# Four graph layers on one core: products with the adjacency moving, layer 1 in one turn, and a gather over three semaphores

## The chip, the cores and the metric

One core of one Trainium2 chip. The time is the device time of one execution of the program in microseconds (us). Its engines are TensorE (PE; PEld is its weight loads), VectorE (DVE), ScalarE (ACT), GpSimd (POOL) and SyncE (SP), each with a queue of its own that runs in program order; semaphores join them.

## The reference, cut to what matters

16 batches (B), 1024 nodes (N), 64 features (C). The adjacency is 0/1 with about four neighbours a node. `nodemask` is all ones.

```python
def gcn(h, adj, W):                       # layer 0
    a = adj + I; d = rowsum(a) ** -0.5
    return relu((d[:, None] * a * d[None, :]) @ (h @ W))
def powers(h, adj, W, b):                 # layer 1, DEPTH = 3
    g = adj + I; d = 1 / (sqrt(rowsum(g)) + 1e-7); g = g * d[:, None] * d[None, :]
    return concat([h, g @ h, g @ g @ h, g @ g @ g @ h]) @ W.T + b
def quantiles(h, adj, mask, W1, b1, W2, b2):   # layer 2
    # drop some neighbours of nodes with more than 10; per feature, sort the neighbours' values and
    # take a weighted sum of the 0.25, 0.5 and 0.75 quantiles (interpolated)
    out = h + agg(h, dropped(adj + I))
    return (relu(out @ W1 + b1) @ W2 + b2) * mask
def last(h, adj, W, b): return adj @ (h @ W) + b   # layer 3
for layer in (gcn, powers, quantiles, last):       # pre-norm, residual
    x = x + layer(relu(layernorm(x)), adj, ...)
```

## The kernel before, in words

A batch is 8 tiles (T) of 128 nodes. The adjacency is loaded tile by tile through two float32 buffers (`load_adjacency` on SP), cast to float16 by ACT (`cast`, which also sums the degrees), and transposed by PE (`transpose_adjacency`), so that `adj_t` holds it turned, in bfloat16. A product with it (`product`, L596) is exact because the float32 operand is split by DVE into three bfloat16 parts (`split`, two subtractions): for each of 8 x 8 blocks the adjacency block is the weights and three parts of 64 columns move, 192 matmuls. The diagonal blocks come from `loop_diag` (`add_loops`), which has the self loops added.

Layer 1 is computed from the inside out: all four products h @ W_i come first (`lin1.i`, four groups on PE, copied by ACT into `g_l1`), and then three products with the adjacency follow, each with a scaling and an addition of the next part (`propagate`).

Layer 2 needs, for each node, the rows of its neighbours. PE and DVE make keys and DVE's MAX8 picks up to eight neighbours for each node of a tile (`row_list`, L1160), with wide rows (8 or more neighbours) handled in two further columns (`wide_drops`, `wide_lists`). `row_numbers` turns the lists into row numbers and raises `rows_listed`. POOL then issues 72 indirect transfers for the batch (`gather`, L403), each fetching one row of 256 bytes for each of 128 nodes from a table in HBM that SP has stored (`store_h2`), into `slots`. DVE sorts the slots by a network (`sort_1` at L979 and L980, `sort_2` to `sort_6` and the merges by `compare` at L971 and L972), weighs and sums them, and PE does the two dense layers (`hidden_rows`, `mlp`).

The program is written out by hand as turns. In a turn each engine does, in its own fixed order, a piece of work for several batches at once. The roles are n (the next batch: its loads and casts), b (layer 0 and the first part of layer 1), p (rest of layer 1, lists, and the start of the gather), c (the sort and the sum of layer 2) and d (the dense end of layer 2, layer 3 and the store), for batches i+1, i, i-1, i-2 and i-3. There are 20 turns. `TR`, `KEY`, `MISC`, `PROD`, `FEAT` and `NORM` number the uses of PSUM banks and of semaphores in the order of the turns, and the waits are made from these numbers.

In a turn DVE's order is: norms and lists of p, `row_numbers(p)`, then the wait for the gather of c (L979 follows it), sorts of c between steps of b, and last `propagate(b, 1)` and `wide_drops(b)`. `gather(p)` on POOL begins when `row_numbers(p)` is done, and it is the turn after in which this batch is c. POOL does nothing else after the start. The transfers of a gather raise two semaphores in turn (LANES = 2), and ahead of each second transfer POOL waits until all earlier ones on the first semaphore have landed:

```python
one = gathered[par][issued[0] % LANES]
if issued[0] % LANES == 0:
    at_least(pool, one, (issued[0] // LANES) * 16)
```

## Time and profile before

| | |
|---|---|
| time, median of 3 runs | 2492.29 us (2474.55 to 2503.77) |
| profiled execution | 2465.37 us, span 2463.5 us |
| PE, PEld busy | 1519.5 us (62%), 1193.8 us (48%) |
| DVE busy | 1664.1 us (68%) |
| ACT busy | 469.8 us (19%) |
| POOL busy | 1345.4 us (55%) |
| PE instructions | 20741 matmuls, each with a weight load |
| granted PE clock, mean | 0.705 of full speed |
| chain that ended last | DVE 31%, DMA 24%, PE 18%, issue 12%, POOL 6% |

The span is the time from the first instruction to the last. Busy time is the share in which an engine had an instruction in it; an engine can be idle because it waits for another, and then its share says little. The granted clock is at one of two levels at any time, 1.2 or 2.4 GHz, and the mean is over the span. The chain goes back from the last instruction to whatever released each step. In a row, "L403" is line 403 of the kernel, `out<-in` its tiles, and the bracket is the idle time ahead of it with what ended it.

### The profile page before, as it was taken

The numbers are of one execution on the slowest core, as the hardware profiler recorded it, in microseconds if no ns is written. First come the engines' busy times: TensorE is split into PE (matmuls) and PEld (weight loads), VectorE is DVE, ScalarE is ACT, GpSimd is POOL, SyncE is SP. The second block draws the span as 40 slices with busy tenths as digits, with TensorE's granted clock in tenths as the row PEclk, the third lists the DMA queues.
The fourth block names the chain that finished last, engine by engine and source line by source line (L and its number), as shares of the span: only waits on it lengthen the run. The fifth ranks groups of instructions, "written<-read, shape, count | busy, mean of one in ns | idle before, by whom it ended". The sixth has DMA issues, their size and how long they took to land.

```text
span 2463.5 us, 48127 instructions
## 1 busy us (share of the span) xinstructions
PE 1519.5 (62%) x20741; PEld 1193.8 (48%) x20741; DVE 1664.1 (68%) x2491; ACT 469.8 (19%) x868; POOL 1345.4 (55%) x1190
## 2 busy tenths in 40 slices
PE   2666567575676767566765756667675767664404
PEld 2555346464554646455554545446554545544303
DVE  1544777869477686948777695777868586867444
ACT  3230221203022120302122030211213130110000
POOL 1036665656646665655566565564656556666630
PEclk9776767676686667677686867767776777766555
DMA  3232232313123231313223131231323131211110
GB/s 98 70 80 30 44 71 31 86 23 94 22 42 70 32 87 22 94 21 68 46 41 77 22 94 21 51 66 27 87 29 90 24 76 21 27 21 27 20 16 5
DMA packets 106544, 121.61 MB, mean 49 GB/s; under 512 B 71326, under 2 KB 71454, under 8 KB 106270
## 3 DMA queue, kind: packets, MB, share of 16 engines
q0 software_dynamic: 36864, 37.82, 13.4%
q1 hardware_dynamic: 69406, 79.95, 10.8%
q8 instruction: 194, 3.18, 0.5%
q14 instruction: 80, 0.66, 0.1%
HBM read 109.23 MB, written 8.45 MB: 48 GB/s over the span
## 4 chain that ended last, share of the span: by engine, by line
DVE 31%; DMA 24%; PE 18%; issue 12%; POOL 6%; another core or an unknown queue 5%; ACT 3%; DVEq 1%; POOLq 0%; ACTq 0%; SPq 0%
DMA slots<-h_rows,row_no 23%; PE ps_prod L596 7%; POOL slots L403 6%; DVE slots L972 4%; PE ps_misc L583 3%; DVE lists L1160 2%; DVE slots L971 2%; PE ps_misc L815 2%; PE ps_tr L575 1%; DVE slots L980 1%; PE ps_misc L768 1%; ACT h_t L439 1%; DVE slots L1052 1%; DVE xc L952 1%
## 5 line engine op out<-in xcount | busy, mean ns | idle before, releaser
L403 POOL DMA_INDIRECT slots<-h_rows,row_no x1152 | 1334.9, 1159 | 1024.3 <-DMA slots<-h_rows,row_no 535.6
L596 PE MATMUL ps_prod<-mid,adj_t 128*128 128x64 bf16 x3584 | 484.1, 212 | 39.2 <-issue 38.4
L596 PE MATMUL ps_prod<-low,adj_t 128*128 128x64 bf16 x3584 | 482.7, 211 | 39.1 <-issue 38.1
L596 PEld LDWEIGHTS ps_prod<-mid,adj_t 128*128 128x128 bf16 x3584 | 379.6, 110 | 57.2 <-issue 56.1
L596 PEld LDWEIGHTS ps_prod<-low,adj_t 128*128 128x128 bf16 x3584 | 379.4, 110 | 44.8 <-issue 44.0
L596 PE MATMUL ps_prod<-y,adj_t 128*128 128x64 bf16 x2688 | 346.9, 207 | 24.8 <-issue 24.0
L596 PEld LDWEIGHTS ps_prod<-y,adj_t 128*128 128x128 bf16 x2688 | 275.6, 107 | 34.2 <-issue 33.0
L1160 DVE MAX8 lists<-ps_key 128x8 f16<-128x1024 f32 x128 | 157.8, 1233 | 58.5 <-PE ps_key L667 30.8
L575 PE MATMUL ps_tr<-ident_f,h 128*64 128x128 f32 x256 | 59.5, 413 | 212.5 <-DVEq L1317 184.6
L439 ACT ACTIVATE adj_t<-ps_tr 128x1024 bf16<-128x1024 f16 x128 | 122.6, 1025 | 265.1 <-PE ps_tr L564 264.5
L815 PE MATMUL ps_misc<-w_l_sb,h_t 65*128 65x256 f32 x256 | 132.8, 673 | 61.5 <-ACT g_l L473 49.6
L439 ACT ACTIVATE h_t<-ps_tr 64x512 f32<-64x512 f32 x128 | 72.6, 586 | 513.6 <-PE ps_tr L575 474.6
L460 ACT ACTIVATE adj_n<-adj_f 128x1024 f16<-128x1024 f32 x128 | 134.6, 1053 | 147.2 <-PE ps_key L631 92.6
L971 DVE TENSOR_TENSOR slots<-slots 128x1280 f32<-128x1280 f32 (+2 forms) x80 | 151.4, 1892 | 8.0 <-DVE select L1108 0.5
L1218 DVE TENSOR_TENSOR y<-ps_prod,scales 128x512 f32<-128x512 f32 x32 | 22.1, 692 | 198.7 <-remote 124.9
L972 DVE TENSOR_TENSOR slots<-slots 128x1280 f32<-128x1280 f32 (+2 forms) x80 | 150.8, 1885 | 0.0
L575 PEld LDWEIGHTS ps_tr<-ident_f,h 128*64 128x64 f32 x256 | 40.9, 170 | 221.9 <-issue 215.1
L596 PE MATMUL ps_prod<-g_l,adj_t 128*128 128x64 bf16 x896 | 138.7, 224 | 12.6 <-issue 12.3
L453 ACT ACTIVATE stat<-stat,eps_col 128x8 f32<-128x8 f32 x64 | 19.2, 299 | 608.8 <-DVEq L955 423.9
L583 PE MATMUL ps_misc<-w_l_sb,h_t 64*128 64x64 f32 x512 | 99.8, 373 | 53.4 <-ACT h_t L439 53.4
L815 PEld LDWEIGHTS ps_misc<-w_l_sb,h_t 65*128 65x128 f32 x256 | 75.1, 324 | 114.9 <-ACT g_l L473 83.4
L583 PEld LDWEIGHTS ps_misc<-w_l_sb,h_t 64*128 64x128 f32 x512 | 94.3, 281 | 65.2 <-ACT h_t L439 65.2
(211 smaller groups left out, 3630.9 us busy)
## 6 DMA issues: line engine op xcount, KB each, us to landing
adj_f<-in_adj SPq DMA_DIRECT2D x128, 512.0 KB
slots<-h_rows,row_no POOLq DMA_INDIRECT x1152
x<-in_x SPq DMA_DIRECT2D x16, 256.0 KB
h_rows<-h SPq DMA_DIRECT2D x16, 256.0 KB
out<-x SPq DMA_DIRECT2D x16, 256.0 KB
y<-in_L_gnn_W SPq DMA_DIRECT2D x1, 64.0 KB
w_sb<-in_L_gnn_W SPq DMA_DIRECT2D x2, 32.0 KB
h_rows<-zeros SPq DMA_DIRECT2D x2, 32.0 KB, 1.5
```

Of the source, the lines that this page charges most:

```text
L403: pool.indirect_dma_start(out=slots[:, slot_of(par, s), t * C:(t + 1) * C], out_offset=None, in_=table[par][:, :], in_offset=bass.Indirect ...
L439: act.activation(dst, view, ACT.Copy, scale=scale).then_inc(tr_free, 1)
L460: act.activation(adj_n[:, t * N:(t + 1) * N], adj_f[:, k % RING, :], ACT.Copy, accum_out=deg[:, t:t + 1]).then_inc(cast_done, 1)
L575: last = nc.tensor.transpose(tr_bank(f"{name}.{i}", g)[0:C, t * P:(t + 1) * P], src[:, tt * C:(tt + 1) * C], ident_f[:, :])
L583: last = nc.tensor.matmul(ps_misc[:, t * C:(t + 1) * C], h_t[0:C, t * P:(t + 1) * P], w_sb[:, :], start=True, stop=True)
L596: last = nc.tensor.matmul(ps_prod[:, t * C:(t + 1) * C], block_t, part(j), start=(j == 0 and k == 0), stop=(j == T - 1 and k == 2))
L768: last = nc.tensor.matmul(ps_misc[:, t * C:(t + 1) * C], hid_t[:, t * P:(t + 1) * P], w2_sb[:, :], start=False, stop=(t == T - 1))
L815: last = nc.tensor.matmul(ps_misc[:, t * 4 * C:(t + 1) * 4 * C], h_t[:, tt * P:(tt + 1) * P], w_l1_sb[:, :], start=True, stop=True)
L952: step(v.scalar_tensor_tensor(tiles(xc), over_c(s_sum), -1.0 / C, tiles(src), ALU.mult, ALU.add))
L971: st.done(v.tensor_tensor(low_to, first, second, ALU.min))
L972: step(v.tensor_tensor(high_to, first, second, ALU.max))
L1160: step(v.max(out=lists[:, t * SLOTS:(t + 1) * SLOTS], in_=read_key(f"row{t}", g)))
```

## The change

The roles p and b become one: layer 1, the lists and the start of the gather are all done in turn b, c is batch i-1 and d is i-2, and there are 19 turns. In a product the parts are now the weights and the adjacency moves: a pair (value and first rest, 128 columns side by side in `y_mid`) and the low part against 512 columns of `adj_t`, 32 matmuls, with the result lying turned in a `ps_tr` bank (`turned_half`). ACT copies it to `columns_t`, and eight float32 matmuls turn it back, multiplying by the layer's weights (`turned_back`) or, in layer 1, by a double identity; self loops come as a product with the identity (`loop_rows`, or `loops=True`). Layer 1's own parts are put into the same bank ahead of the products by `own_weights`, so `g_l1`, `layer1_parts`, `own_part`, `layer1_in`, `layer0_in`, `add_loops` and the additions of `g_l1` go. Layers 0 and 3 multiply by the adjacency first and by the weights after. The gather raises three semaphores in turn and waits ahead of each transfer for the earlier ones of its own semaphore. `adj_t` and `select_t` have two buffers in place of three. On ACT the casts of the next batch lie between its copies: tile 0 and 1 beside norm1, tiles 2 to 5 ahead of the first half of v1, 6 and 7 around its second half; the copies of v2, agg, v3 and h3 follow. Core of the diff ("..." also stands for removed lines of the old order; the definitions of `n`, `p` and the renamed buffers are left out):

```diff
-    LANES = 2
+    LANES = 3
...
-    for i in range(-1, B + 3):
+    for i in range(-1, B + 2):
         turns.append({role: (i + ahead if 0 <= i + ahead < B else None)
-                      for role, ahead in (("n", 1), ("b", 0), ("p", -1), ("c", -2), ("d", -3))})
...
+                      for role, ahead in (("n", 1), ("b", 0), ("c", -1), ("d", -2))})
...
                 if n is not None:
+                    load_x(n)
                     load_adjacency(n, range(RING))
                 if n == 0:
                     sp.wait_ge(const_pool, 1)
                     settle(sp)
                     for i in range(2):
                         sp.dma_start(table[i][N:ROWS, :], zeros[:, :]).then_inc(zero_rows, 16)
-                if p is not None:
-                    store_h2(p)
                 if d is not None:
                     store_result(d)
                 if n is not None:
-                    load_x(n)
                     load_adjacency(n, range(RING, T))
+                if b is not None:
+                    store_h2(b)
...
                     one = gathered[par][issued[0] % LANES]
-                    if issued[0] % LANES == 0:
-                        at_least(pool, one, (issued[0] // LANES) * 16)
+                    at_least(pool, one, (issued[0] // LANES) * 16)
...
             for turn in turns:
-                if turn["p"] is not None:
-                    gather(turn["p"])
+                if turn["b"] is not None:
+                    gather(turn["b"])
...
+            def own_weights(name, g, part):
+                for i in range(2):
+                    tr_turn(f"{name}.{i}", g)
+                    nc.tensor.matmul(tr_bank(f"{name}.{i}", g)[:, :], w_l1_sb[:, part, :],
+                                     h1_t[:, i * HALF:(i + 1) * HALF], start=True, stop=False)
+
+            def turned_half(name, g, i, pair_of, low_of, begun=False, loops=False):
+                dst = tr_bank(f"{name}.{i}", g)
+                if i == 0:
+                    pe.wait_ge(parts_ready, PARTS[name, g] + 1)
+                tr_turn(f"{name}.{i}", g)
+                settle(pe)
+                for j in range(T):
+                    cols = slice(j * N + i * HALF, j * N + (i + 1) * HALF)
+                    if j > 0:
+                        nc.tensor.matmul(dst[0:C, :], low_of[:, j * C:(j + 1) * C], adj_t[g % 2][:, cols],
+                                         start=False, stop=False)
+                    last = nc.tensor.matmul(dst[:, :], top_halves(pair_of)[:, j, :], adj_t[g % 2][:, cols],
+                                            start=(j == 0 and not begun), stop=(j == T - 1))
+                    if j == 0:
+                        nc.tensor.matmul(dst[0:C, :], low_of[:, j * C:(j + 1) * C], adj_t[g % 2][:, cols],
+                                         start=False, stop=False)
+                        for t in range(T // 2 if loops else 0):
+                            cols, tt = slice(t * P, (t + 1) * P), i * (T // 2) + t
+                            nc.tensor.matmul(dst[:, cols], top_halves(pair_of)[:, tt, :], ident_b[:, :], start=False,
+                                             stop=False)
+                            nc.tensor.matmul(dst[0:C, cols], low_of[:, tt * C:(tt + 1) * C], ident_b[:, :],
+                                             start=False, stop=False)
+                last.then_inc(tr_full, 1)
+
+            def prod_turn(name, g):
                 at_least(pe, prod_free, PROD[name, g])
...
+
+            def turned_back(name, columns, g, weights, start):
+                for i in range(2):
+                    pe.wait_ge(tr_free, TR[f"{columns}.{i}", g] + 1)
+                    for t in range(i * (T // 2), (i + 1) * (T // 2)):
+                        last = nc.tensor.matmul(ps_prod[:, t * C:(t + 1) * C], columns_t[:, t * P:(t + 1) * P],
+                                                weights[:, :], start=start, stop=(start or t == T - 1))
                 last.then_inc(prod_full, 1)
 
...
+            def loop_rows(name, g):
+                prod_turn(name, g)
+                nc.tensor.matmul(ps_prod[:, :], ident_f[:, :], y, start=True, stop=False)
 
...
             for turn in turns:
...
+                b, c = [turn[role] for role in "bc"]
+                if b is not None:
+                    place_of(b)
+                    transpose_adjacency(b)
+                    pe.wait_ge(tr_free, TR[f"adj{T - 1}", b] + 1)
+                    for i in range(2):
+                        turned_half("h0", b, i, y_mid, low, loops=True)
+                    prod_turn("lin0", b)
+                    turned_back("lin0", "h0", b, w_l0_sb, True)
+                    pe.wait_ge(select_ready, b + 1)
+                    compact(b)
+                if c is not None:
+                    slow_pe(c)
+                if b is not None:
+                    wide_pairs(b)
+                    transpose_select(b)
+                    transpose_features("h1", b, lambda t: h_rows[:, t, :], C + 1)
+                    pe.wait_ge(tr_free, TR["h1.1", b] + 1)
+                    prod_turn("lin1", b)
                     for t in range(T):
...
+                        last = nc.tensor.matmul(ps_prod[:, t * C:(t + 1) * C], h1_t[:, t * P:(t + 1) * P],
+                                                w_l1_sb[:, DEPTH, 0:C], start=True, stop=True)
+                    last.then_inc(prod_full, 1)
+                    own_weights("v1", b, DEPTH - 1)
+                    for i in range(2):
+                        turned_half("v1", b, i, y_mid, low, begun=True)
+                    loop_rows("v1", b)
+                    turned_back("v1", "v1", b, both_ident, False)
+                if c is not None:
+                    spread_wide(c)
+                if b is not None:
+                    own_weights("v2", b, DEPTH - 2)
+                    for i in range(2):
+                        turned_half("v2", b, i, y_mid, low, begun=True)
+                    loop_rows("v2", b)
+                    turned_back("v2", "v2", b, both_ident, False)
+                if c is not None:
+                    transpose_features("agg", c, lambda t: agg[:, t, :], C)
+                if b is not None:
+                    own_weights("v3", b, DEPTH - 3)
+                if c is not None:
+                    hidden_rows(c, 0)
+                if b is not None:
+                    turned_half("v3", b, 0, y_mid, low, begun=True)
+                if c is not None:
+                    hidden_rows(c, 1)
+                if b is not None:
+                    turned_half("v3", b, 1, y_mid, low, begun=True)
+                    loop_rows("v3", b)
+                    pe.wait_ge(dropped_ready, b + 1)
+                    row_keys(b, 0)
+                    turned_back("v3", "v3", b, both_ident, False)
+                    row_keys(b, 1)
+                    cross_drops(b)
+                    row_keys(b, 2)
+                    count_over(b)
+                if c is not None:
+                    mlp_rows(c)
+                if b is not None:
+                    row_keys(b, 3)
+                    row_keys(b, 4)
+                if c is not None:
+                    for i in range(2):
+                        turned_half("h3", c, i, z_mid, low_z)
+                if b is not None:
+                    row_keys(b, 5)
+                    row_keys(b, 6)
+                if c is not None:
+                    prod_turn("lin3", c)
                     nc.tensor.matmul(ps_prod[:, :], ones[0:3, :],
                                      bias_rows[:, 1, :].unsqueeze(1).to_broadcast([3, T, C]), start=True, stop=False)
...
+            def split(value_and_rest, last):
+                value, rest = value_and_rest[:, :, 0:C], value_and_rest[:, :, C:2 * C]
+                tops = top_halves(value_and_rest)
+                step(v.tensor_tensor(rest, value, tops[:, :, 0:C], ALU.subtract))
+                step(v.tensor_tensor(tiles(last), rest, tops[:, :, C:2 * C], ALU.subtract))
                 dve.sem_inc(parts_ready, 1)
...
+                dve.sem_inc(prod_free, 1)
+                split(y_mid, low)
+
+            def layer1_out(g):
+                dve.wait_ge(prod_full, PROD["v3", g] + 1)
+                step(v.tensor_tensor(y, by_tile(ps_prod), over_c(d1[g % 2]), ALU.mult))
+                dve.sem_inc(prod_free, 1)
+                step(v.tensor_tensor(tiles(x[g % 4]), tiles(x[g % 4]), y, ALU.add))
+
+            def add_layer3(g):
+                dve.wait_ge(prod_full, PROD["lin3", g] + 1)
+                step(v.tensor_tensor(x[g % 4][:, :], x[g % 4][:, :], ps_prod[:, :], ALU.add))
+                dve.sem_inc(prod_free, 1)
+                dve.sem_inc(result_ready, 1)
+
+            def aggregate(g):
+                step(v.tensor_tensor(agg, agg, tiles(h2[g % 2]), ALU.add))
...
             for turn in turns:
...
+                n, b, c, d = [turn[role] for role in "nbcd"]
                 st.restart()
 
                 def row_lists(first, last):
...
+                    if b is not None:
                         for t in range(first, last):
...
+                            row_list(b, t)
+
+                if c is not None:
+                    weights(c)
+                if b is not None:
+                    select_wide(b)
                 if d is not None:
...
+                    add_layer3(d)
                 if c is not None:
                     for one in gathered[c % 2]:
                         dve.wait_ge(one, (c // 2 + 1) * GATHERS // LANES * 16)
                     dve.wait_ge(h2_in_slot, c + 1)
                     sort_1(c)
+                    st.wait()
+                    sort_2(c)
+                    sort_3(c)
+                if b is not None:
+                    layer0_out(b)
+                    norm_stats(x[b % 4], y)
+                if c is not None:
+                    sort_4(c)
+                if b is not None:
+                    norm_apply("norm1", b, h_rows[:, :, 0:C], s_root)
+                    dve.sem_inc(feat_ready, 1)
+                    wide_keys(b)
+                if c is not None:
+                    sort_5(c)
+                    sort_6(c)
                     slow_v(c)
                     st.wait()
...
                     merge_first(c)
                 if b is not None:
...
+                    propagate(b, "lin1")
                 if c is not None:
                     merge_rest(c)
                     wide_sum(c)
+                if n is not None:
+                    degrees(n)
+                if b is not None:
+                    propagate(b, "v1")
+                if c is not None:
                     narrow_weighing(c)
                     narrow_sum(c)
...
+                    aggregate(c)
+                if b is not None:
+                    propagate(b, "v2")
+                    widest(listed[:, :], key_w[:, :], key_left)
+                    wide_drops(b)
+                row_lists(0, 2)
+                if b is not None:
+                    layer1_out(b)
+                    wide_lists(b)
+                row_lists(2, 3)
+                if b is not None:
+                    flag_crowds(b)
+                if c is not None:
+                    add_mlp(c)
+                    norm_stats(x[c % 4], z)
+                row_lists(3, 4)
+                if c is not None:
+                    norm_apply("norm3", c, z)
+                    split(z_mid, low_z)
+                if b is not None:
+                    norm_stats(x[b % 4], tiles(h2[b % 2]))
+                row_lists(4, 5)
+                if b is not None:
+                    norm_apply("norm2", b, tiles(h2[b % 2]))
+                    dve.sem_inc(h2_ready, 1)
+                row_lists(5, 6)
                 if n is not None:
...
+                    dve.wait_ge(x_loaded, (n + 1) * 16)
+                    norm_stats(x[n % 4], y)
+                row_lists(6, 7)
+                if n is not None:
+                    norm_apply("norm0", n, y, d0[n % 2])
+                    split(y_mid, low)
+                row_lists(7, 8)
+                if b is not None:
+                    row_numbers(b)
```

## Rows read from the trace of the kernel before

**Rows 1.** Page, the costliest groups: busy us, mean ns | idle before, releaser; the gather.
```profile
L403 POOL DMA_INDIRECT slots<-h_rows,row_no x1152 | 1334.9, 1159 | 1024.3 <-DMA slots<-h_rows,row_no 535.6
```
**Rows 2.** DVE in order of time (start us, us long, [idle before, releaser]), one steady turn.
```profile
1126.79 0.20 DVE L1165 TENSOR_SCALAR row_no<-row_no_f 128x81 int32<-128x81 f32 x1
...
1267.35 2.83 DVE L979 TENSOR_TENSOR slots<-slots 128x2560 f32<-128x2560 f32 x1 [0.45 <-DMA slots<-h_rows,row_no]
```
**Rows 3.** POOL in order of time: the first gather's start, then a steady gather.
```profile
147.68 1.15 POOL L403 DMA_INDIRECT slots<-h_rows,row_no  x1 [134.01 <-DVEq L1166]
...
1127.86 3.02 POOL L403 DMA_INDIRECT slots<-h_rows,row_no  x1 [12.76 <-DVEq L1166]
...
1263.21 1.16 POOL L403 DMA_INDIRECT slots<-h_rows,row_no  x1 [0.30 <-issue]
1267.77 3.22 POOL L403 DMA_INDIRECT slots<-h_rows,row_no  x1 [3.40 <-DVEq L1166]
```
**Rows 4.** DVE in order of time: its waits for PE in that turn.
```profile
1205.18 0.69 DVE L1218 TENSOR_TENSOR y<-ps_prod,scales 128x512 f32<-128x512 f32 x1 [9.41 <-PE ps_prod L596]
...
1229.20 0.69 DVE L1251 TENSOR_TENSOR z<-ps_misc,mask 128x512 f32<-128x512 f32 x1 [3.76 <-PE ps_misc L768]
...
1244.31 0.69 DVE L1225 TENSOR_TENSOR y<-ps_prod,scales 128x512 f32<-128x512 f32 x1 [8.91 <-remote]
...
1256.93 1.23 DVE L1160 MAX8 lists<-ps_key 128x8 f16<-128x1024 f32 x1 [3.06 <-issue]
...
1261.30 0.69 DVE L1196 TENSOR_TENSOR y<-ps_misc,scales 128x512 f32<-128x512 f32 x1 [1.57 <-PE ps_misc L583]
```
**Rows 5.** DVE in order of time: steps of that turn by their starts.
```profile
1132.83 0.69 DVE L1288 TENSOR_TENSOR x<-x,ps_prod 128x512 f32<-128x512 f32 x1
...
1137.19 2.83 DVE L971 TENSOR_TENSOR slots<-slots 128x2560 f32<-128x2560 f32 x1
...
1143.10 1.22 DVE L1108 TENSOR_TENSOR select<-places,place 128x1024 bf16<-128x1024 f16 x1
...
1170.40 0.43 DVE L971 TENSOR_TENSOR xc<-merged 128x256 f32<-128x256 f32 x1
...
1178.91 4.03 DVE L1052 TENSOR_TENSOR slots<-slots,weight 128x1536 f32<-128x1536 f32 x3
...
1186.93 0.69 DVE L1209 TENSOR_TENSOR mid<-g_l 128x512 f32<-128x512 f32 x1
```
**Rows 6.** POOL in order of time: the end of the last gather.
```profile
2327.96 0.94 POOL L403 DMA_INDIRECT slots<-h_rows,row_no  x1 [0.49 <-DMA slots<-h_rows,row_no]
...
2370.73 0.94 POOL L403 DMA_INDIRECT slots<-h_rows,row_no  x1 [1.77 <-DMA slots<-h_rows,row_no]
2371.97 0.94 POOL L403 DMA_INDIRECT slots<-h_rows,row_no  x1 [0.31 <-issue]
```
**Rows 7.** DVE in order of time: the sort behind the last gather, the last addition.
```profile
2375.93 2.83 DVE L979 TENSOR_TENSOR slots<-slots 128x2560 f32<-128x2560 f32 x1 [48.67 <-DMA slots<-h_rows,row_no]
...
2459.64 0.69 DVE L1288 TENSOR_TENSOR x<-x,ps_prod 128x512 f32<-128x512 f32 x1 [8.71 <-PE ps_prod L795]
```
**Rows 8.** Groups by line on DVE: busy us, mean ns | idle before.
```profile
L1220 DVE TENSOR_TENSOR y<-y,g_l 128x512 f32<-128x512 f32 x32 | 22.2, 694 | 5.1 <-DVE y L1218 0.5
```
**Rows 9.** PE in order of time: one product's first and last matmul of 192, other forms.
```profile
57.28 3.62 PE L627 MATMUL ps_key<-adj_n,select 128*128 128x512 f16 x16
...
92.98 0.24 PE L596 MATMUL ps_prod<-g_l,loop_diag 128*128 128x64 bf16 x1 [2.56 <-DVEq L1211]
...
100.80 0.19 PE L596 MATMUL ps_prod<-low,loop_diag 128*128 128x64 bf16 x1
...
137.37 3.67 PE L583 MATMUL ps_misc<-w_l_sb,h_t 64*128 64x64 f32 x16 [0.68 <-ACT h_t L439]
...
1259.27 2.00 PE L583 MATMUL ps_misc<-w_l_sb,h_t 64*128 64x64 f32 x16 [0.68 <-ACT h_t L439]
...
2426.67 2.07 PE L684 MATMUL ps_misc<-h_t,w_sb 64*128 64x512 f32 x2 [0.68 <-ACT h_t L439]
```

455 lines of the change are left out of this document (141 added, 314 removed).

## The prediction

> **What bounds the kernel now.** I read four views, in this order: the costliest groups of the page, then DVE, POOL and PE in order of time over one steady turn, then the same over the drain at the end, where engines have little else to do. The page's group of gather transfers [rows 1] shows POOL busy 1335 us in 1152 transfers, 72 for each batch, and 536 us of waiting for its own earlier transfers. So a gather is slow; what matters is whether anybody waits for it. In a steady turn DVE writes the row numbers at 1126.8 and starts its first sort 0.45 us later, without waiting; a turn later that sort starts at 1267.35 after a wait of 0.45 us on the gather [rows 2]. POOL starts the 72 transfers at 1127.86, issues the last at 1263.21 and starts the next gather at 1267.77 [rows 3]. The turn is 139.9 us, the gather about 139 us including its last landing, and it runs under a whole turn of DVE work because the sort uses the gather that was started one turn before. DVE and gather are near balance; neither waits long for the other.
>
> DVE's other waits in that turn are five, all for PE: 9.41 + 3.76 + 8.91 + 3.06 + 1.57 = 26.7 us [rows 4]. DVE's own work with the small gaps between its steps is then 139.9 - 26.7 - 0.4 = 112.8 us.
>
> **The change part by part. 1, the order of the turn.** After the change, row_numbers(b) is the last step of turn b on DVE, and rows_listed is raised only there. POOL's gather(b) waits for it. In the next turn DVE does weights(c), select_wide(b), add_layer3(d), and then waits for the gather of the batch whose numbers it has just written. Nothing else may pass: DVE works in program order, and all the sorts, layer 0's output, norm1 and the layer-1 chain are queued behind the wait. PE, whose h1 transposes wait for DVE, and ACT stop after their share of the next adjacency. The gather goes from hidden to exposed. What stays beside it is add_layer3 and weights, 1137.19 - 1132.83 = 4.4 us, and select_wide, 1.22 us plus its short first instruction, 1.7 us [rows 5].
>
> **2, the length of an exposed gather.** Its first transfers now meet an idle DVE. Beside the 2560-column sorts a POOL transfer took 3.02 us [rows 3]; otherwise it takes 0.94, with 0.30 to the next [rows 6]. Issue alone allows one each 1.245 us, or 90 us for 72. With two semaphores the last gather, DVE idle beside it, made 13 pairs from 2327.96 to 2370.73: 3.29 us a pair, 1.645 a transfer; each pair waited for the landing of the transfer two before, so a landing is seen about 3.3 us after its start [rows 6]. With three semaphores and a wait ahead of each, transfer k waits for k-3: three issue times are 3.74 us, more than 3.3, so the wait is mostly over when it is reached. A wait already satisfied costs nothing that I can find: the 0.30 us is there without one too. I take 1.28 us a transfer, a little over issue for the landings that come late. From the last start to DVE's sort it was 2375.93 - 2371.97 = 4.0 us [rows 6, 7], from the row numbers to the first transfer 0.9. Gather: 0.9 + 71 x 1.28 + 4.0 = 96 us; bounds 93 (issue) and 0.9 + 71 x 1.645 + 4.0 = 122 (the rate with two semaphores).
>
> The Trainium skill, DMA: Bandwidth & Descriptors, "Latency and other measured facts", puts the fixed cost of a DMA at about 2 us; by it three in flight would leave issue alone, and the sum would have 93 in place of 96. The row shows 3.3 from start to seen landing, of which 0.94 is issue, so they are not far apart.
>
> **3, DVE's own work behind the gather.** 112.8 less the 4.4 and 1.7 that lie under the gather is 106.7. Gone are four 512-column instructions at 0.69 us, 0.73 with the gap [rows 8]: two adds of g_l1, own_part, layer0_in's scaling; and add_loops, under 1 us. New are one such instruction (propagate for "lin1"; its split takes the place of layer1_in) and the small scaling in norm0. The five splits, three more norms, lists, sorts are what they were, only moved. Net -2.9: 104 us; bounds 102 and 107 (strided writes into y_mid, which no row shows: no gain, and at most 3 us).
>
> **4, PE's products and what DVE waits.** A product had 192 matmuls of 64 columns, 12,288 columns; it now has 32 of 512 columns, 16,384. It is longer in columns and far shorter in instructions. Then come one float32 matmul of 512 columns (loop_rows) and eight of 64 (turned_back), with ACT's copies under them. Prices: 16 matmuls of 512 took 3.62 us at the full clock, so 32 take 7.0 [rows 9]. A product that began after idling took 92.98 to 101.0, 8.0 us; the extra 4096 columns come at its end, 8 x 0.215 = 1.7, so 9.7, which I take. Wholly at half clock: 14. The eight float32 matmuls took 2.00 us at the high level and 3.67 at the low, the 512-column one 2.07 at the low and so about 1.1 at the high [rows 9]: 3.1 to 5.7. With 0.4 for semaphores, a chain from parts to product is 13.2 us (10.5 to 20).
>
> DVE has cover: merge_rest and wide_sum, 1170.40 to 1178.91, 8.5, plus degrees 1.1 behind "lin1"; the narrow weighing and sum, 1178.91 to 1186.93, 8.0, plus aggregate 1.6 behind "v1" [rows 5]. Wait for v1: 13.2 - 9.6 = 3.6. For v2, with spread_wide and own_weights not quite hidden (1.5): 14.7 - 9.6 = 5.1. Behind v2 PE does the agg transposes, own_weights and hidden_rows (5.5), the product with one more hidden_rows (10.8), loop_rows and row_keys(0) (2.3), 18.6 in all, against 11.4 on DVE (propagate, widest, wide_drops): 7.2. Then row 1 waits for turned_back: 1.8; add_mlp 2; the list row 5 behind the h3 product (10.9 against 5.4): 5.5. The sum is 25 us; lin1 and lin3 hide. Bounds 12 and 50, by the high and the low level. On SP, store_h2(b) now stands behind the last adjacency loads, which wait for the casts; these end near the v1 copies, some 60 us before norm2, and from norm2 to the row numbers DVE has about 10 us more, which cover the store that gather(b) also waits for. If that cover were gone, the store would lengthen each turn by its few us.
>
> **The sum.** A turn from one gathered sort to the next: 104 + 25 + 96 = 225 us against 139.9. Head: the first row numbers came at about 147 in the trace, where POOL first started at 147.68 [rows 3]; layer 1 now lies inside it, the products' fetches and g_l1 copies don't: 148. Tail: from the last gathered sort to the end 2463.5 - 2375.9 = 88 us [rows 7], no new term. Total: 148 + 96 + 15 x 225 + 88 = 3707, + 2 around the span = 3709, against 2465.4 for the profiled execution. The one turn fewer (19 for 20) is in this sum: it ends the pipeline earlier by no more than the drain of one gather. The three runs of before have their median 27 us above the profiled one; I forecast for the median: **3735 us**, 50% slower.
>
> **Rivals.** A, three lanes give nothing: if landings queue behind each other, three in flight land no faster than two and the gather stays at 1.645 a transfer. For it: 3 of those 13 pairs took 3.77 to 3.97 us. Against: others of them took 2.8 us, close to issue, with two in flight and the adjacency's loads elsewhere. 26 us for each of 16 gathers: 4150 us. B, PE stays at the low level: in rows, PE's clock is at 1.2 GHz after each idle stretch (the 3.67 and 2.07 rows), and now it idles under most of every gather and between chains. Waits go to 50 us: 15 x 25 more, 4110 us. The Trainium skill, TensorE: Matmul & The Clock Gate, "Part 1: The HAM clock gate", has the same rule, that the default is half rate and activity releases it; it speaks against this change, which leaves PE less to do. C, the fast side: the sort does not wait. Its place is DVE's wait on the gathered semaphores, its price 16 x 90 us; turns would be 135 us and the kernel about 2400 us. To break even at 2465 the exposed part of a gather may be 18 us, 0.25 us a transfer, where POOL alone is busy 0.94. It holds only if I misread which batch the wait names. D, the new products do not cost PE waits at all (12 us): 3540 us.
>
> **Chances.** Forecast 0.65, D's side 0.09, A 0.10, B 0.13, C 0.02; no case ends near the old time, 0.01. About 1% is what a measurement of this kernel tells from no change. Bounds together: 93 + 102 + 12 = 207 a turn gives 3460, 122 + 107 + 50 gives 4540. The range for 8 in 10 reaches from D to B: 3560 to 4120. Faster 0.02, within 1% 0.01, slower 0.97.
>
> **What would show it.** In the profile after: a DVE wait of some 85 to 90 us on the gather once per turn, at the line of sort_1, 16 times; POOL's transfers at 1.25 to 1.3 us with nearly no DMA wait (A: a DMA wait of 0.4 each); POOL's idle time about 130 us a turn on rows_listed; DVE busy time slightly under before's, its share near 43%; PE busy well down, its matmuls of 512 columns at 0.22 us (B: 0.43); DVE waits for PE some 25 us a turn. A turn near 140 us, or a gather wait of under 20 us, proves the forecast wrong at its first step.

## The result

The changed kernel takes **3740.18 us** (median of 4 runs, 3732.29 to 3748.17) where the kernel before, run beside it, takes 2498.03 (4 runs, 2474.55 to 2518.18): ratio **1.502**, 95% interval 1.4902 to 1.5137. The ratio goes by fast runs alone and leaves out the run of before at 2518.18, which is over 1.5% above its fastest. The forecast of 3735 us is met within 5 us. That flatters it: the sum was 3709 against a profiled execution, and this one took 3748.17 (span 3746.4), 39 more.

The page of the kernel after: its engines (busy us and share, instructions), the granted clock in 40 slices, its costliest group, DVE's sort, and three groups of PE that now wait for nothing the profile shows ("issue").

```profile
PE 1865.0 (50%) x8885; PEld 908.6 (24%) x8997; DVE 1621.3 (43%) x2443; ACT 463.6 (12%) x756; POOL 1108.7 (30%) x1194
...
PEclk9758677595775857668586775857758577695855
...
L404 POOL DMA_INDIRECT slots<-h_rows,row_no x1152 | 1097.9, 953 | 2545.1 <-DVEq L1184 2160.0
...
L1005 DVE TENSOR_TENSOR slots<-slots 128x2560 f32<-128x2560 f32 x16 | 45.2, 2826 | 1462.2 <-DMA slots<-h_rows,row_no 1462.2
...
L659 PE MATMUL ps_key<-select,key_col 128*128 128x128 bf16 x128 | 31.2, 263 | 231.6 <-issue 231.6
L633 PE MATMUL ps_tr<-ident_b,select 128*128 128x128 bf16 x128 | 29.0, 273 | 210.1 <-issue 210.1
L656 PE MATMUL ps_key<-key_mask,select 128*128 128x2 f16 x128 | 16.4, 165 | 193.5 <-issue 193.5
```

DVE's busy time hardly moved (1664.1 before, 1621.3 now); its share of the span fell from 68% to 43% because it stands idle. PE has fewer instructions (8885 matmuls for 20741) but is busy longer, 1865.0 us for 1519.5. The sort waits 1462.2 us in 16 waits, 91.4 each, where a steady one of [rows 2] waited 0.45. POOL is busy 953 ns a transfer, where it was 1159 [rows 1]: its transfers no longer run beside DVE's sorts.

DVE of the kernel after in order of time (start us, us long, what it did, [idle before, releaser]), one steady turn: from the row numbers to the next ones, with every wait over 1 us.

```profile
1515.40 0.20 DVE L1183 TENSOR_SCALAR row_no<-row_no_f 128x81 int32<-128x81 f32 x1
...
1612.45 2.83 DVE L1005 TENSOR_TENSOR slots<-slots 128x2560 f32<-128x2560 f32 x1 [90.73 <-DMA slots<-h_rows,row_no]
...
1664.97 0.17 DVE L1115 TENSOR_SCALAR wide<-stat 128x8 bf16<-128x8 f32 x1 [5.52 <-ACT root L471]
...
1681.25 0.69 DVE L1220 TENSOR_TENSOR y_mid<-ps_prod,scales 128x512 f32<-128x512 f32 x1 [3.47 <-PE ps_prod L613]
...
1698.53 1.23 DVE L1178 MAX8 lists<-ps_key 128x8 f16<-128x1024 f32 x1 [6.00 <-PE ps_key L683]
1701.25 1.23 DVE L1178 MAX8 lists<-ps_key 128x8 f16<-128x1024 f32 x1 [1.49 <-PE ps_key L683]
...
1709.30 0.69 DVE L1245 TENSOR_TENSOR z_mid<-ps_misc,mask 128x512 f32<-128x512 f32 x1 [1.71 <-PE ps_misc L773]
...
1731.24 1.23 DVE L1178 MAX8 lists<-ps_key 128x8 f16<-128x1024 f32 x1 [8.15 <-PE ps_key L683]
...
1741.35 0.20 DVE L1183 TENSOR_SCALAR row_no<-row_no_f 128x81 int32<-128x81 f32 x1
```

The turn is 1741.35 - 1515.40 = 225.95 us. From row numbers to sort it is 97.05; the six later waits, five for PE and one for ACT, sum to 26.3; what is left, 102.6, is DVE's own work. In the kernel before, the same step of a turn came 139.9 us after the last one.

POOL of the kernel after in order of time: the gather of that turn, its first and last transfer.

```profile
1516.47 0.95 POOL L404 DMA_INDIRECT slots<-h_rows,row_no  x1 [135.47 <-DVEq L1184]
...
1607.88 0.95 POOL L404 DMA_INDIRECT slots<-h_rows,row_no  x1 [0.83 <-DMA slots<-h_rows,row_no]
```

71 intervals in 91.41 us, 1.287 each ([rows 3]: 71 in 135.35, 1.906), and 135 us of POOL waiting for the next row numbers. POOL and DVE take turns at waiting for each other.

### The profile page after: what moved, and what is told of

Same layout as the page of the kernel before. It is cut to its first block, busy times and chain, and to the rows that moved or that the text cites. A ratio compares the mean times of both kernels' runs of the same rounds, so it can differ in the third digit from the quotient of the medians.

```text
span 3746.4 us, 24269 instructions
## 1 busy us (share of the span) xinstructions
PE 1865.0 (50%) x8885; PEld 908.6 (24%) x8997; DVE 1621.3 (43%) x2443; ACT 463.6 (12%) x756; POOL 1108.7 (30%) x1194
## 4 chain that ended last, share of the span: by engine, by line
issue 39%; DVE 27%; PE 27%; POOL 4%; ACT 1%; DMA 1%; DVEq 1%; POOLq 0%; SPq 0%; ACTq 0%
PE ps_tr L593 9%; PE ps_tr L591 8%; POOL slots L404 3%; DVE slots L998 3%; DVE lists L1178 3%; DVE slots L997 3%; PE ps_prod L613 2%; PE ps_tr L596 1%; PE ps_misc L773 1%; DVE slots L1005 1%; DVE slots L1006 1%; PE ps_misc L702 1%; PE ps_tr L579 1%; DVE slots L1031 1%; DVE xc L974 1%
## 5 line engine op out<-in xcount | busy, mean ns | idle before, releaser
L404 POOL DMA_INDIRECT slots<-h_rows,row_no x1152 | 1097.9, 953 | 2545.1 <-DVEq L1184 2160.0
L1005 DVE TENSOR_TENSOR slots<-slots 128x2560 f32<-128x2560 f32 x16 | 45.2, 2826 | 1462.2 <-DMA slots<-h_rows,row_no 1462.2
L593 PE MATMUL ps_tr<-adj_t,y_mid 128*128 128x512 bf16 x960 | 393.7, 418 | 0.0
L591 PE MATMUL ps_tr<-adj_t,low 128*64 128x512 bf16 x896 | 391.9, 437 | 0.0
L442 ACT ACTIVATE columns_t<-ps_tr 128x512 f32<-128x512 f32 (+1 forms) x192 | 112.8, 595 | 1210.3 <-PE ps_tr L593 845.7
L593 PEld LDWEIGHTS ps_tr<-adj_t,y_mid 128*128 128x128 bf16 x1024 | 96.5, 98 | 407.0 <-issue 407.0
L593 PE MATMUL ps_tr<-adj_t,z_mid 128*128 128x512 bf16 x255 | 112.0, 450 | 78.1 <-DVEq L991 78.1
L591 PEld LDWEIGHTS ps_tr<-adj_t,low 128*64 128x64 bf16 x896 | 99.3, 111 | 199.9 <-issue 199.9
L579 PE MATMUL ps_tr<-h_t,w_l_sb 65*128 65x512 f32 x192 | 122.7, 773 | 3.7 <-ACT columns_t L442 3.7
L997 DVE TENSOR_TENSOR slots<-slots 128x2560 f32<-128x2560 f32 (+1 forms) x64 | 116.8, 1825 | 5.6
L998 DVE TENSOR_TENSOR slots<-slots 128x2560 f32<-128x2560 f32 (+1 forms) x64 | 116.3, 1818 | 0.0
L596 PE MATMUL ps_tr<-adj_t,low 128*64 128x512 bf16 x128 | 56.4, 441 | 111.8 <-DVEq L991 78.2
L562 PE MATMUL ps_tr<-ident_h,adj_n 128*128 128x128 f16 x1024 | 92.9, 252 | 31.2 <-ACT adj_t L442 30.9
```

What stands on the lines that cost most here:

```text
L404: pool.indirect_dma_start(out=slots[:, slot_of(par, s), t * C:(t + 1) * C], out_offset=None, in_=table[par][:, :], in_offset=bass.Indirect ...
L442: act.activation(dst, view, ACT.Copy, scale=scale).then_inc(tr_free, 1)
L562: last = nc.tensor.transpose(view[:, j, :], adj_n[:, t * N + j * P:t * N + (j + 1) * P], ident_h[:, :])
L579: nc.tensor.matmul(tr_bank(f"{name}.{i}", g)[:, :], w_l1_sb[:, part, :], h1_t[:, i * HALF:(i + 1) * HALF], start=True, stop=False)
L591: nc.tensor.matmul(dst[0:C, :], low_of[:, j * C:(j + 1) * C], adj_t[g % 2][:, cols], start=False, stop=False)
L593: last = nc.tensor.matmul(dst[:, :], top_halves(pair_of)[:, j, :], adj_t[g % 2][:, cols], start=(j == 0 and not begun), stop=(j == T - 1))
```

## The experiments

Eleven of the kernels below, in three groups, each group on one chip with its own runs of the kernel before (2437.7, 2510.04 and 2518.21 us), and a twelfth alone (2444.41). Each ratio is to the before of its own group, since that moved by 3% between chips; where a time is set beside the 3740.18 of the changed kernel, whose own before took 2498.03, the chip is another one (its before 2.4% lower in the first group, 0.5 and 0.8% higher in the second and third), so the sums of waits in the traces are given beside it.

**1. The order alone.** The kernel before, with DVE waiting behind the row numbers for the gather that they start; products and semaphores as before.

```
                 if p is not None:
                     row_numbers(p)
+                    for one in gathered[p % 2]:
+                        dve.wait_ge(one, (p // 2 + 1) * GATHERS // LANES * 16)
```

> The kernel before, with one thing of the change: DVE waits, right behind row_numbers(p), until that gather has landed. Theory: a quiet gather over two semaphores is 122 us, DVE's work 113, its PE waits some 22 to 27: 257 us a turn, 147 + 15 x 257 + 122 + 78 + 88 = 4290 us (4100 to 4400). If the new products cause the loss instead, holding the gather costs under 600 us, since PE and ACT would work ahead: below 3100.

4000.69 us (3996.67 to 4002.31), ratio 1.6414, interval 1.6337 to 1.6491. One place of a wait, with not an instruction of work added, costs 1563 us, more than the whole change does. The forecast was over by 290 us, and its range was missed: in its trace the gather runs at 1.585 us a transfer, not 1.645, and DVE's wait is 117.2 us; and with PE now catching up under the wait, DVE's waits for PE fell to about 227 us in the span from about 495 (sums of its wait rows released by PE, by something remote or by issue), that is by 17 us a turn. A turn there is about 240 us.

**2. The change with two semaphores.** The wait stands ahead of every second transfer again.

```
-    LANES = 3
+    LANES = 2
...
-                    at_least(pool, one, (issued[0] // LANES) * 16)
+                    if issued[0] % LANES == 0:
+                        at_least(pool, one, (issued[0] // LANES) * 16)
```

> The kernel after with two semaphores and the old wait ahead of each second transfer. Theory: 1.645 us a transfer in place of 1.28, 25 us more for each of 16 gathers: 4140 us (4080 to 4200). Rival (the third transfer in flight gives nothing because landings queue): 3740 us.

4095.69 us (4090.1 to 4102.48), ratio 1.6813, interval 1.6731 to 1.6895. The third semaphore is worth about 355 us, 22 a turn, where the gather is exposed; by the traces, DVE's sixteen waits for the gather sum to 1807.4 us against 1462.2. This refutes rival A. Against the run above, on the same chip and with a gather as exposed, the rest of the change costs 4095.69 - 4000.69 = 95 us. By the traces the first gather starts 11 us later, from there to the last one's start it is 164 us longer, 248.6 against 237.7 a turn, and behind that, where the change has one turn fewer, 83 us shorter. How much of the 11 us a turn is the products and how much their order, no run parts.

**3. Four semaphores.** LANES = 4 in the kernel after.

> The changed kernel with four semaphores in place of three. Theory (with three the gather already runs at POOL's issue rate, 1.287 against 1.25 us): 16 x 71 x 0.035 = 40 us less at most, 3700 us, 3680 to 3745. Rival (landings still hold POOL back with three): 3650 us or less.

3722.63 us (3721.54 to 3726.03). Its gather runs at 1.258 us a transfer, DVE's sixteen waits sum to 1439.2. With three, POOL was within 0.03 us of that, and its waits say the same: 23 us less in sum, where 40 at most was expected.

**4. Half of the transfers.** Every second transfer of a gather left out.

```
                 def row(column, s, t):
+                    if len(left) % 2 == 0:
+                        left.append(0)
+                        return
+                    left.append(0)
                     one = gathered[par][issued[0] % LANES]
```

> The changed kernel with every second transfer of a gather left out (36 instead of 72; another result), the places it would have filled set to zero once at the start. Theory (each exposed transfer costs its issue time, 1.287 us, and nothing else hides behind it): DVE's wait falls from 91 to 45 us, 16 x 36 x 1.287 = 741 us less than the changed kernel's 3740, so 3000 us, 2950 to 3050. Rival (latency or bandwidth of the landings, or other work, fills part of the wait): 3150 us or more.

3001.93 us (2999.27 to 3005.33): 738 us less than 3740, forecast 741. DVE's waits for the gather sum to 704.8 us. So an exposed transfer costs its issue time and nothing hides behind it.

**5. Shorter products.** The matmuls on low parts for j > 0 left out of each product. There are 14 of them, seven in each half, so 18 of 32 stay (the 15 and the 17 in the expectation are miscounted).

```
-                    if j > 0:
-                        nc.tensor.matmul(dst[0:C, :], low_of[:, j * C:(j + 1) * C], adj_t[g % 2][:, cols],
-                                         start=False, stop=False)
```

> The changed kernel with the 15 matmuls on the low parts of every product after the first left out (another result, same order): a product of 17 matmuls instead of 32. Theory (DVE waits for the products, about 26 us a turn): the waits fall by about 15 us a turn, 16 turns: 3500 us, 3440 to 3560. Rival (DVE's waits hang on latencies and copies, not on matmul time): 3700 us or more.

3504.16 us (3497.86 to 3508.74), 236 us under 3740. One turn of this kernel, DVE in order of time: its wait for the gather, the step at the degrees, and its waits for PE over 1 us.

```profile
1505.70 2.83 DVE L1002 TENSOR_TENSOR slots<-slots 128x2560 f32<-128x2560 f32 x1 [91.28 <-DMA slots<-h_rows,row_no]
...
1554.71 0.17 DVE L1112 TENSOR_SCALAR wide<-stat 128x8 bf16<-128x8 f32 x1 [0.74 <-ACT root L471]
...
1584.06 1.23 DVE L1175 MAX8 lists<-ps_key 128x8 f16<-128x1024 f32 x1 [5.02 <-PE ps_key L680]
1586.78 1.23 DVE L1175 MAX8 lists<-ps_key 128x8 f16<-128x1024 f32 x1 [1.49 <-PE ps_key L680]
...
1594.31 0.69 DVE L1242 TENSOR_TENSOR z_mid<-ps_misc,mask 128x512 f32<-128x512 f32 x1 [1.19 <-PE ps_misc L770]
...
1609.69 1.23 DVE L1175 MAX8 lists<-ps_key 128x8 f16<-128x1024 f32 x1 [1.59 <-PE ps_key L680]
```

10 us are left of 26.3: the 5.52 at the degrees is 0.74, the 3.47 is gone whole, and the 8.15 of the last list is 1.59. The gather's 91 stays. DVE does wait for the new products' matmul time.

**6. The change with the order mended.** The sort one turn later (c at -2, d at -3, 20 turns, three buffers for adj_t and select_t, weights behind the row numbers); products and three semaphores as in the change.

```
-                      for role, ahead in (("n", 1), ("b", 0), ("c", -1), ("d", -2))})
+                      for role, ahead in (("n", 1), ("b", 0), ("c", -2), ("d", -3))})
...
                 if b is not None:
                     row_numbers(b)
+                    weights(b)
```

> The kernel after, with the sort one turn later: c is batch i-2 and d is i-3 again, weights(b) follows row_numbers(b), adj_t and select_t have three buffers, 20 turns. The new products and the three semaphores stay. Theory (the exposed gather is the whole loss): the 91 us wait at the sort goes, a turn is 104 + 6 + 25 us plus 5 to 10 us of layer 0's product, which now has no gather to hide under: 140 to 145 us, 2450 us in all (2350 to 2600), level with before. Rival (the new products, or layer 1's chain in one turn, cost as much as the gather): it stays above 2900 us.

2871.04 us (four runs: 2845.96, 2848.5, 2893.57 and 2977.32, too far apart for an interval of the ratio), beside 2437.7 before; by the two lowest it is 1.17 of before. Neither theory: the order wins back some 870 to 890 us, and over 400 are missing. The profile has the sort waiting for nothing. DVE's waits by PE, "remote" and "issue" sum to 970 us instead, where they were 496 before, and PE's own idle time for "issue" to 398. That opened a second question, which the next runs are about.

**7. Three semaphores alone.** The kernel before with LANES = 3 and the wait ahead of each transfer; old order, old products.

> The kernel before with the semaphores of the change alone: three, and a wait ahead of each transfer. Theory: a gather shortens from 136 to about 115 us, but only the last one has anybody waiting long for it: 25 to 40 us less, 2455 us. Rival (more transfers in flight slow down PE's instruction supply and so its products): 2500 to 2550 us.

2947.3 us (2940.94 to 2960.32), ratio **1.2086**, interval 1.2028 to 1.2144. The rival's side, and more than four times its size (510 us where it had at most 110). The waits view of this kernel, and of the kernel before (engine, line waited for: us in total, times, longest us):

```profile
PE ps_prod L595 <- issue: 584.9, 540, 3.3
DVE y L1217 <- PE ps_prod L595: 563.7, 16, 51.1
```

```profile
DVE y L1218 <- remote: 124.9, 16, 13.9
DVE y L1218 <- PE ps_prod L596: 64.1, 13, 9.4
PE ps_prod L596 <- issue: 147.6, 333, 1.6
```

That is 437 us more of PE idle in its products with no semaphore to blame, and DVE's waits for such a product went from at most 13.9 us to as much as 51.1. In all, DVE's waits by PE, "remote" and "issue" sum to 1000 us where they were 496, and the two spans differ by 495 (2958.6 and 2463.5): the loss is DVE waiting for late matmuls. PE in order of time under a gather, still the kernel with three semaphores:

```profile
1308.04 0.21 PE L595 MATMUL ps_prod<-g_l,adj_t 128*128 128x64 bf16 x1 [1.19 <-issue]
1308.07 0.23 PE L595 MATMUL ps_prod<-mid,adj_t 128*128 128x64 bf16 x1
1308.12 0.24 PE L595 MATMUL ps_prod<-low,adj_t 128*128 128x64 bf16 x1
1309.47 0.21 PE L595 MATMUL ps_prod<-g_l,adj_t 128*128 128x64 bf16 x1 [1.11 <-issue]
```

POOL in order of time beside it, and then DVE, which waits for that product:

```profile
1309.59 0.95 POOL L402 DMA_INDIRECT slots<-h_rows,row_no  x1 [0.30 <-issue]
1310.84 0.95 POOL L402 DMA_INDIRECT slots<-h_rows,row_no  x1 [0.30 <-issue]
```

```profile
1326.10 0.69 DVE L1217 TENSOR_TENSOR y<-ps_prod,scales 128x512 f32<-128x512 f32 x1 [37.34 <-PE ps_prod L595]
```

PE gets a few matmuls each 1.4 us and nothing between, while POOL starts a transfer each 1.25 us. A table of the same trace by stretches (PE, PEld, DVE, ACT, POOL busy us and instructions, clock, DMA share, GB/s) shows the size: 29 matmuls in 20 us while the gather runs, 260 in the 20 us at whose beginning it ends. The clock is at its low level (0.50) in the first, but the matmuls there last 0.24 us and less, and the rest is idle time.

```profile
1300.00:1320.00 20.00, 4.34 (x29) 2.12 (x28) 0.00 (x0) 0.00 (x0) 14.29 (x16) 0.50 0.33 24
1320.00:1340.00 20.00, 13.90 (x260) 10.77 (x260) 12.29 (x30) 2.79 (x5) 1.06 (x2) 0.83 0.21 6
```

**8. The wait ahead of each, two semaphores.** The kernel before with only the condition on the wait taken off: is it the wait or the pace?

> The kernel before, two semaphores, but a wait ahead of each transfer instead of every second: at most two in flight. Theory (what slows TensorE is the rate at which transfers are issued, the third in flight): 2440 us, 2400 to 2520, with TensorE's gaps no larger than before; the gather itself may get a little longer, 1.65 us a transfer or more. Rival (the wait ahead of each transfer is what costs): near the 2947 us of three semaphores.

2461.01 us (2442.94 to 2469.41), ratio 0.9794, interval 0.9722 to 0.9866. The wait costs nothing and gains 2%; what the gain comes from is not shown. PE's idle time for issue in its products is 131.4 us.

**9. Three semaphores, slower pace.** As 7, with one thing more behind each transfer:

```
+        spacer = sb("spacer", [P, 256], f32)
...
                         .then_inc(one, 16)
+                    step(pool.memset(spacer[:, :], 0.0))
```

> The kernel before with three semaphores and a wait ahead of each transfer, as in the run that took 21% longer, but with a small memset (128x256, into a tile nobody reads) on POOL behind every transfer, so that transfers start about 1.65 us apart instead of 1.25. Theory (TensorE is slowed by the rate at which transfers are issued, not by the number of semaphores): near the kernel before, ratio 0.97 to 1.03, DVE's longest wait for a product back at about 10 us. Rival (three semaphores or the waits are the cost): ratio over 1.12.

2440.2 us (2427.71 to 2457.36), ratio **0.9692**, interval 0.9631 to 0.9754: from 21% slower to 3% faster by 1152 useless memsets. Its waits view:

```profile
PE ps_prod L597 <- issue: 118.6, 327, 0.5
```

The longest gap is 0.5 us, against 3.3 with three semaphores and no spacing. DVE's longest wait for a product is 16.5 us, where about 10 was expected; the kernel before has 13.9. The four kernels with the old products, over one steady gather each (from first start to last start, 71 intervals):

| kernel | us a transfer | PE idle for issue in products | time against before |
|---|---|---|---|
| three semaphores | 1.57 | 584.9 | 1.2086 |
| three and spacing | 1.79 | 118.6 | 0.9692 |
| before | 1.91 | 147.6 | 1 |
| two, wait ahead of each | 1.88 | 131.4 | 0.9794 |

So neither the semaphores nor the waits are the cost, but transfers issued back to back beside PE's work. It is the pace in short stretches that tells: the mean of the first row is 1.57 because its start lies under DVE's sorts, and 1.25 where PE stands. Intervals under 1.33 us come up to 32 in a row with three semaphores, at most three in a row before and in experiment 8, and never with the spacing. Why PE's instructions come late is not settled; see below.

**10. The mended order with two semaphores,** with the old wait ahead of each second transfer.

> The changed kernel with the sort put back one turn later and the two semaphores with the old wait before every second transfer: only the products are new. Theory (order costs the time, three transfers in flight starve TensorE; the new products are about even): 2400 us, 2330 to 2480, DVE not waiting more than a few us for the gather, a turn of 132 to 142 us. Rival (the new products themselves are slow beside a gather, which is why the pipelined kernel with three semaphores took 2871): over 2600 us.

2464.82 us (2449.73 to 2469.91), ratio 0.981, interval 0.976 to 0.9861. With the order and the pace put back, the new products are no loss. PE's idle time for issue is 62 us in all, where it was 398 with three semaphores (experiment 6).

**11. The same with the wait ahead of each transfer.**

> As the pipelined kernel with two semaphores, but with the wait ahead of each transfer. Theory (only the third transfer in flight costs): within 2% of that kernel. Rival (the wait itself costs): slower by over 5%.

2449.77 us (2442.85 to 2452.25), ratio 0.9757, interval 0.9693 to 0.982. It is within 0.6% of that kernel, as expected, and as good as experiment 8 with the old products (0.9794, intervals overlap): beside this wait the products neither gain nor lose anything that shows.

**12. Mended order, three semaphores, spacing.**

> The changed kernel with the sort one turn later, three semaphores, and the spacing memset behind every transfer: the best of what the runs pointed to. Theory (at 1.55 us or more between transfers TensorE is not slowed, and the turn is DVE's: 110 us of own work and about 25 us of waits for TensorE): 2410 us on a chip where before takes 2510, ratio 0.955 to 0.975. Rival (the new products need the longer turn anyway, nothing is left to gain over two semaphores with a wait each): ratio 0.975 to 0.985.

2417.43 us (2411.03 to 2427.11), beside 2444.41 before: ratio 0.9906, interval 0.9874 to 0.9938. The lowest time of all, with 2410 forecast, but outside both ratios expected: the ratio was worked out for a chip where the kernel before takes 2510, and this one ran it in 2444. Faster than before by 0.9%; whether it beats experiments 8, 9 and 11 these runs do not say, as they did not share a chip.

## Why the prediction was right

**Step 1, the order.** Right, and it is the whole sign. The sort's wait is where it was put, 16 times, 91.4 us where "85 to 90" was written, and rival C, the sort that does not wait, has no trace of it; experiment 1 has the loss from this step alone, and experiments 10 and 11, with the order mended and the pace put back, have none.

**Step 2, the exposed gather.** 96 us forecast, 97.05 in the steady turn: 1.07 to the first transfer, 71 x 1.287 against 71 x 1.28, and 4.57 behind the last start against 4.0. "A wait already satisfied costs nothing" held. Experiments 3 and 4 confirm the rate and its price; experiment 2 refutes rival A, whose 26 us a turn were 22. The page of the Trainium skill, DMA: Bandwidth & Descriptors, section "Latency and other measured facts", by which three in flight leave issue alone, gave 93. The 97.05 is above both; the rate itself is where that rule puts it, 1.287 us where issue alone is 1.25, and 1.258 with four semaphores. Of the 3.8 us over 0.9 + 71 x 1.245 + 4.0 = 93.3, 3.0 are the rate and 0.6 the last landing, 4.57 us from start to sort where both sums had 4.0. By the Trainium skill's 2 us, two in flight would leave issue alone as well, and there the runs differ: with two it ran at 1.60 (experiment 2).

What the step left out: it priced three transfers in flight for the gather and not for the engines beside it. In this kernel that was free, by luck of the order. In the profile after, PE works on the next batch's keys under fifteen of the sixteen gathers, and in the turn shown it gets one matmul each 2.80 us for most of the gather:

```profile
1568.90 0.16 PE L656 MATMUL ps_key<-key_mask,select 128*128 128x2 f16 x1 [2.64 <-issue]
1571.70 0.26 PE L659 MATMUL ps_key<-select,key_col 128*128 128x128 bf16 x1 [2.64 <-issue]
1574.50 0.26 PE L659 MATMUL ps_key<-select,key_col 128*128 128x128 bf16 x1 [2.54 <-issue]
1577.30 0.26 PE L659 MATMUL ps_key<-select,key_col 128*128 128x128 bf16 x1 [2.54 <-issue]
```

These are the 635 us of the page's three "issue" groups. With two semaphores, where the kernel is otherwise the same (experiment 2, PE in order of time), the same three groups idle 31 us in all, and the 24 matmuls that took 63 us here are done in 1.3:

```profile
1679.53 0.35 PE L657 MATMUL ps_key<-key_mask,select 128*128 128x2 f16 x8 [1.48 <-issue]
1679.74 0.61 PE L660 MATMUL ps_key<-select,key_col 128*128 128x128 bf16 x8
1680.19 0.61 PE L634 MATMUL ps_tr<-ident_b,select 128*128 128x128 bf16 x8
```

In the kernel after DVE stands in the gather's wait meanwhile, so nobody waits for them; experiment 4, with half as long a gather, came within 2 us of its forecast, without a term for it. Had the order been right, the third semaphore would have been what spoils the kernel: with the order mended it takes 1.17 of the time of before (experiment 6), with two semaphores 0.981 (experiment 10).

**Step 3, DVE's own work.** 104 forecast, 102.6 measured, 1.4 us under.

**Step 4, PE.** The sum of the waits was 25 and is 26.3; its parts are less good. The first wait was forecast at v1, 3.6, and is met one step ahead of it, at the degrees, 5.52, by ACT's root. It is still the wait for v1's product: ACT takes the root behind its copy of v1's second half, and that copy waits for PE. ACT in order of time:

```profile
1663.07 0.60 ACT L442 ACTIVATE columns_t<-ps_tr 128x512 f32<-128x512 f32 x1 [3.39 <-PE ps_tr L593]
...
1664.73 0.21 ACT L471 ACTIVATE root<-stat 128x8 f32<-128x8 f32 x1
```

In the last turn that has products but no next batch, and so no degrees, the wait stands at v1 itself, 6.62 us; with 18 matmuls in place of 32 it is 0.74 (experiment 5). So the step was right and its size too small. v2 was 5.1 and is 3.47. The list rows 0 and 1 were 7.2 and 1.8 and are 6.00 and 1.49; the mlp was 2 and is 1.71; row 5 was 5.5 and is 8.15. The price per matmul was wrong: 32 matmuls were put at 7.0 us, 0.22 each (twice the 3.62 of [rows 9] is 7.2). They come mostly every 0.33 us at the high level and 0.55 at the low, PE in order of time in the kernel after, first a product begun warm, then one begun after idling:

```profile
1670.24 0.40 PE L591 MATMUL ps_tr<-adj_t,low 128*64 128x512 bf16 x1
1670.58 0.39 PE L593 MATMUL ps_tr<-adj_t,y_mid 128*128 128x512 bf16 x1
1670.90 0.40 PE L591 MATMUL ps_tr<-adj_t,low 128*64 128x512 bf16 x1
...
```

```profile
1653.32 0.64 PE L591 MATMUL ps_tr<-adj_t,low 128*64 128x512 bf16 x1
1653.89 0.61 PE L593 MATMUL ps_tr<-adj_t,y_mid 128*128 128x512 bf16 x1
1654.43 0.63 PE L591 MATMUL ps_tr<-adj_t,low 128*64 128x512 bf16 x1
```

A warm product takes 9.9 us, a cold one 11.2. The forecast of 9.7 came out near it by adding the cold start of [rows 9] to a floor that was too low. The row it was taken from was another line's, with one weight load for each 512 columns as here; what makes these slower was not tested. With it falls one of the signs: "PE busy well down" was written, and it went up, from 1519.5 to 1865.0 us. Of rival B: in 1650 to 1700 the mean granted clock is 0.95, that is, PE is at 2.4 GHz for nearly all of v1, v2 and v3; the low level holds for most of the gather (0.62 over 1515 to 1612) and in the 38 us after it (0.50), where few wait for PE. In 1700 to 1741 it is 0.83: the h3 product begins at the low level behind 4.94 us of idling, and DVE's longest wait for PE, 8.15, stands behind it. So rival B holds in part: against the 9.9 of a warm product it costs 1.3 us at v1 and 2.5 at h3, which takes 12.4. By the Trainium skill's TensorE: Matmul & The Clock Gate, "Part 1: The HAM clock gate", activity releases the clock, and the trace agrees: it was at the low level after the idle stretch and rose within the first product (matmuls 0.55 us apart until 1654.98, then 0.33). Rival D, products that cost no waits, is refuted by experiment 5: with 18 matmuls in place of 32 the turn loses 14 us.

**The sum.** Forecast for the profile 148 + 96 + 15 x 225 + 88 + 2 = 3709; measured 154.65 + 96.29 to the first sort, then (3661.00 - 250.94) / 15 = 227.3 a turn, then 85.4 to the end, 3746.4. So the turns are 35 us short in all (the one read above, 225.95, is among the shorter), the head 7. The 27 us added because the runs of before lay above its profiled execution had no such counterpart: the median after is 8 us below the profiled execution. The sum was 39 us short for the profile, and 27 and 8 us made up for it in the 3735: that it came within 5 us is luck. (Of the bounds, the upper one, 4540, lacks the 29 us that the lower one has; it should be 4570.) The head has two waits that were not seen: at turn 0's degrees, 15 us, and at v2, 14.5 us.

## What to carry to other kernels

When a step is moved past a wait, ask first which turn's data the wait names: producer and consumer of a slow transfer in one turn put all of it on the path, 97 us a turn here, and no saving in instructions comes near. Price a faster queue for its neighbours too: the third semaphore took 22 us a turn off an exposed gather, and put 32 a turn on a kernel whose gather was hidden. Where a transfer is hidden anyway, slow it down to just inside its cover and see whether the busy engines gain.

## What the runs showed of the hardware that was not expected

- With indirect gather transfers issued every 1.25 us, PE's matmuls come late with no semaphore that the profile shows: one each 2.80 us (kernel after, 128x128 and 128x2), one each 1.4 to 2.1 us (experiment 6, single float32 matmuls of 512 columns), a few of 64 columns each 1.4 us (experiment 7). Gaps between starts are near multiples of 0.70 us: 0.71, 1.42, 2.10, 2.80. With transfers paced by a memset, 1.79 us apart on average, the longest such gap in the products is 0.5 us.
- The DMA share in that stretch of experiment 7 is 0.33 at 24 GB/s, so the engines are not full. The trace's packets of the kind "instruction" are no slower there: between the first and last starts of the gathers they take 0.94 us in the median in experiment 7 and 0.95 in the kernel before. That something else on the way of PE's instructions is held up by the gather is a guess that would fit; no run shows it, nor whether it is the number in flight or the rate that decides, since slowing the rate lowers both.
- A gather transfer costs POOL 0.95 us and 0.30 to the next, 1.258 in all with four semaphores, and a wait on a semaphore that is already up adds nothing to it.
